# Self-attention scores contracted over 64 rows, two heads in the two row halves of TensorE

**Profiler page.** One profiled execution on the slowest core, in us unless ns is written; L12 is line 12 of the kernel. 1 busy time (PEld: TensorE's weight loads), 2 busy tenths in 40 slices (PEclk: granted clock), 3 DMA queues, 4 the chain that ended last, 5 costly groups with the idle time before them and its releaser, 6 DMA issues. The chain is left out here.

```text
span 1616.4 us, 22943 instructions
## 1 busy us (share of the span) xinstructions
PE 1268.1 (78%) x8402; PEld 602.9 (37%) x8402; DVE 1148.7 (71%) x2611; ACT 740.6 (46%) x1366; POOL 595.6 (37%) x285
## 2 busy tenths in 40 slices
PE   3789899999999767788889898989898885294234
PEld 2423233333333246434444444444444332172023
DVE  6588788788788057478676767778685751986777
ACT  2226677777777833112333243333333342316922
POOL 9100000000000003034756475656566696423634
PEclk9969999999999996888999899999999997596667
DMA  3550012031000032530403112131313001610001
GB/s 99 107 106 2 2 26 30 2 42 14 2 1 2 1 146 78 143 62 13 103 21 92 32 51 62 53 71 53 71 46 78 13 10 55 209 54 0 1 0 53
DMA packets 36615, 81.01 MB, mean 50 GB/s; under 512 B 5985, under 2 KB 16322, under 8 KB 36102
## 3 DMA queue, kind: packets, MB, share of 16 engines
q1 hardware_dynamic: 36310, 79.27, 18.8%
q0 software_dynamic: 192, 0.27, 0.2%
HBM read 51.33 MB, written 28.19 MB: 49 GB/s over the span
## 5 line engine op out<-in xcount | busy, mean ns | idle before, releaser
L1094 POOL TENSOR_TENSOR total<-total,xprobs 128x1410 f32<-128x1410 f32 (+12 forms) x160 | 398.0, 2488 | 287.8 <-ACT xprobs L1127 282.7
L1127 ACT ACTIVATE xprobs<-psum 128x193 f32<-128x193 f32 (+5 forms) x560 | 223.1, 428 | 441.6 <-PE psum L1268 220.5
L492 ACT ACTIVATE probs<-psum,c 128x512 f32<-128x512 f32 (+3 forms) x640 | 351.3, 624 | 153.2 <-PE psum L598 87.8
L1163 DVE CUSTOM_DVE_ANT_0 xjunk<-psum,contraction_rows 128x512 f16<-128x512 f32 (+3 forms) x448 | 239.7, 583 | 80.1 <-PE psum L1222 41.7
L519 DVE TENSOR_REDUCE mx<-psum 128x1 f32<-128x512 f32 x384 | 251.7, 685 | 50.1 <-PE psum L559 49.1
L559 PE MATMUL psum<-contraction_rows 128*128 128x512 f16 (+3 forms) x640 | 219.5, 363 | 12.3 <-PEq L184 8.6
L594 PE MATMUL psum<-contraction_rows 128*128 128x512 f16 (+3 forms) x640 | 211.4, 352 | 3.2 <-DMA contraction_rows<-shift_T_rows 3.2
L1249 PE MATMUL psum<-xprobs,v_st 128*64 128x193 f32 (+5 forms) x1120 | 188.8, 454 | 7.9 <-ACT xprobs L1127 7.6
L1217 PE MATMUL psum<-KHL,QHH 128*128 128x512 f16 (+3 forms) x448 | 149.7, 355 | 47.7 <-DVE xdense L1151 18.7
L1267 PE MATMUL psum<-QHH,KHL 128*128 128x193 f16 (+5 forms) x560 | 168.2, 306 | 2.6 <-ACT xprobs L1127 2.4
L1268 PE MATMUL psum<-contraction_rows,KM 128*128 128x193 f16 (+5 forms) x560 | 167.0, 303 | 0.0
(11 more groups left out here) (187 smaller groups left out, 1679.7 us busy)
## 6 DMA issues: line engine op xcount, KB each, us to landing
xdense_qk<-xdense SPq DMA_DIRECT2D x32, 400.2 KB, 4.0
contraction_rows<-dense_qk SPq DMA_DIRECT2D x32, 256.0 KB
QHH<-xdense_qk SPq DMA_DIRECT2D x16, 400.2 KB, 7.0
KHL<-xdense_qk SPq DMA_DIRECT2D x16, 400.2 KB, 6.9
at<-att_x SPq DMA_DIRECT2D x3, 2048.0 KB, 8.3
att_x<-att SPq DMA_DIRECT2D x8, 448.0 KB, 2.5
contraction_rows<-xdense_qk SPq DMA_DIRECT2D x8, 400.2 KB, 10.2
KM<-xdense_qk SPq DMA_DIRECT2D x8, 400.2 KB, 11.4
```

What stands on the lines that cost most here:

```text
L492: nc.scalar.activation(probs[:, i % SETS, j, q0:], s_ps(n)[:, q0:], ACT.Exp, bias=bias[:, kt - CT * c + CT * (NCH - 1), hh:hh + 1], scale= ...
L1094: nc.gpsimd.tensor_tensor(total[0:rows, c, :, q0:n], total[0:rows, c, :, q0:n], probs[0:rows, i % SETS, :, q0:n], ALU.add).then_inc(sum_do ...
L1127: nc.scalar.activation(probs[0:rows, i % SETS, h, lo:hi], s_ps(n)[0:rows, 0:hi - lo], ACT.Exp, scale=1.0 / XONE).then_inc(exp_done, 1)
L1163: nc.vector.tensor_tensor_reduce(out=junk[0:rows, n % RING, 0:keys], in0=bank[0:rows, 0:keys], in1=m.key_add[0:rows, k0:k0 + keys], scale= ...
```

**Timings so far.**

| | us |
|---|---|
| median of 3 runs | 1617.65 |
| lowest, highest | 1616.86, 1619.76 |
| span of the profiled execution | 1616.4 |
| PE, DVE, ACT, POOL busy | 1268.1, 1148.7, 740.6, 595.6 |

**Task.**

```python
q, k, v = heads(x @ Wq + bq), heads(x @ Wk + bk), heads(x @ Wv + bv)
scores = jnp.einsum('bhqd,bhkd->bhqk', q, k) * (1.0 / np.sqrt(hd)) + bias[None]
attn = jax.nn.softmax(scores, axis=-1)
out = jnp.einsum('bhqk,bhkd->bhqd', attn, v)
out = out.transpose(0, 2, 1, 3).reshape(B, S, D)
return out @ Wf + bf
...
x = _layernorm(x + _L0_attn_ref(x, ...), axis=-1)
x = _layernorm(x + _L0_xattn_ref(x, ctx_1024, mask_BxS2_bk0, ...), axis=-1)
x = _layernorm(x + _L0_ffn_ref(x, ...), axis=-1)
```

**Modification.** The contraction rows of a head become three products of parts (the low by low one is left out), 48 rows, and the two rows behind them, in 64 rows. Even heads lie on partitions 0 to 63, odd ones on 64 to 127. Score and maximum matmuls take one half each. The causal mask of a maximum, which VectorE added, is now added by TensorE in two matmuls of 64 contraction rows; that of a score takes two where it took one. Each bank still holds one head's matmul. The weighting comes after the third tile of a set, and the items of the maxima go through the heads innermost.

```diff
     for side, parts in ((m.Q4, (0, 0, 1)), (m.K4, (2, 3, 2))):        # was (0, 0, 1, 1), (2, 3, 2, 3)
+        for half in range(2):
+            for i, part in enumerate(parts):
+                at = HALF * half + HD * i
+                sp.dma_start(side[at:at + HD, par, :, :],
+                             d.dense[part, dt, heads, :].rearrange("(j h d) q -> h d j q", h=2, d=HD)[half]).then_inc(loaded, 16)
...
-    return 16 * 12 * n
+    return 16 * 16 * n
...
-        for j in range(GH):
-            for i in range(-(-keys // BANK)):
+        for i in range(-(-keys // BANK)):
+            for j in range(GH):
...
-                        sp.dma_start(m.Q4[ROW_R:ROW_R + 2, g % 2, :, CH * c:CH * c + CH],
-                                     d.shift_T[s % 2].rearrange("o (j t) q -> o j (t q)", j=GH)).then_inc(shift_in, 16)
+                        for half in range(2):
+                            at = HALF * half + ROW_R
+                            sp.dma_start(m.Q4[at:at + 2, g % 2, :, CH * c:CH * c + CH],
+                                         d.shift_T[s % 2].rearrange("o (j h t) q -> h o j (t q)", h=2, t=CT)[half]
+                                         ).then_inc(shift_in, 16)
...
-                        if k0 + keys == P * (CT * c + t + 1):
-
-                            nc.vector.tensor_tensor_reduce(
-                                out=junk[:, n % RING, 0:keys], in0=bank[:, 0:keys], in1=m.causal_add[:, BANK - keys:BANK],
-                                scale=1.0, scalar=-3.0e38, op0=ALU.add, op1=ALU.max,
-                                accum_out=mx[c][:, j, t, i:i + 1]).then_inc(aux_used, 1)
-                        else:
-                            nc.vector.reduce_max(mx[c][:, j, t, i:i + 1], bank[:, 0:keys], AX).then_inc(aux_used, 1)
+                        nc.vector.reduce_max(mx[c][:, j, t, i:i + 1], bank[:, 0:keys], AX).then_inc(aux_used, 1)
...
-                        last = nc.tensor.matmul(bank[:, 0:keys], m.Q4[:, g % 2, j, q:q + P], m.K4[:, g % 2, j, k0:k0 + keys],
-                                                start=True, stop=True)
+                        rows = slice(HALF * (j % 2), HALF * (j % 2) + HALF)
+                        last = nc.tensor.matmul(bank[:, 0:keys], m.Q4[rows, g % 2, j // 2, q:q + P],
+                                                m.K4[rows, g % 2, j // 2, k0:k0 + keys], start=True, stop=True)
+                        if k0 + keys == P * (CT * c + t + 1):
+
+                            at = keys - P
+                            for i, cut in enumerate((0, HALF)):
+                                last = nc.tensor.matmul(bank[:, at + cut:keys], big_half[rows, i, :],
+                                                        half_qk[rows, i, cut:], start=False, stop=True,
+                                                        skip_group_check=True)
...
-                    last = nc.tensor.matmul(s_ps(n)[:, q0:], m.K4[:, g % 2, j, P * kt:P * kt + P],
-                                            m.Q4[:, g % 2, j, CH * c + q0:CH * c + CH], start=True, stop=True)
+                    rows = slice(HALF * (j % 2), HALF * (j % 2) + HALF)
+                    last = nc.tensor.matmul(s_ps(n)[:, q0:], m.K4[rows, g % 2, j // 2, P * kt:P * kt + P],
+                                            m.Q4[rows, g % 2, j // 2, CH * c + q0:CH * c + CH], start=True, stop=True)
                     if kt >= CT * c:
 
-                        last = nc.tensor.matmul(s_ps(n)[:, q0:q0 + P], m.big_ident, m.tri_kq, start=False, stop=True,
-                                                skip_group_check=True)
+                        for i, width in enumerate((HALF, P)):
+                            last = nc.tensor.matmul(s_ps(n)[:, q0:q0 + width], big_half[rows, i, :],
+                                                    half_kq[rows, i, 0:width], start=False, stop=True,
+                                                    skip_group_check=True)
...
-                    if j == 1 and i:
+                    if j == 2 and i:
                         weigh(*sets[i - 1])
```

More of the change, by code:

```diff
@@ L38 @@
 SELF_ONE = WS * WS * 4.0
-ROW_R, ROW_ALIBI = 64, 65
+HALF = 64
+ROW_R = 48
 BIG = 16384.0
@@ L85, in constants @@
     f32["ident"] = np.eye(P, dtype=np.float32)
-    tri = np.zeros((P, BANK), np.float32)
-    tri[:, BANK - P:] = np.where(p[None, :] > p[:, None], BIG * NEG, 0.0)
-    f32["causal_add"] = tri
     f16 = {}
@@ L93, in constants @@
     f16["tri_qk"] = np.where(p[None, :] > p[:, None], NEG, 0.0)
[L95 to L98, removed]
+    r = p[:, None, None] % HALF + HALF * np.arange(2)[None, :, None]
+    f16["big_half"] = np.where(p[None, None, :] == r, BIG, 0.0).reshape(P, -1)
+    f16["half_kq"] = np.where(r > p[None, None, :], NEG, 0.0).reshape(P, -1)
+    f16["half_qk"] = np.where(p[None, None, :] > r, NEG, 0.0).reshape(P, -1)
+    rows = np.zeros((7 * GH, S))
+    for par in range(2):
+        rows[GH * (2 * par + 1):GH * (2 * par + 2)] = SELF_ONE * sl[GH * par:GH * par + GH, None]
+    rows[4 * GH:5 * GH] = SELF_ONE
+    rows[5 * GH:6 * GH] = np.arange(S)
     return f32, {k: v.astype(np.float16) for k, v in f16.items()}, rows.astype(np.float16)
@@ L124, in load_group_rows @@
     heads = slice(GH * HD * par, GH * HD * par + GH * HD)
[L125 to L132, removed]
+    for side, parts in ((m.Q4, (0, 0, 1)), (m.K4, (2, 3, 2))):
+        for half in range(2):
[3 more added lines that the diff above has]
+                             d.dense[part, dt, heads, :].rearrange("(j h d) q -> h d j q", h=2, d=HD)[half]).then_inc(loaded, 16)
+    for side, src in ((m.Q4, par), (m.K4, 2)):
+        for half in range(2):
+            at = HALF * half + ROW_R
+            sp.dma_start(side[at:at + 2, par, :, :],
+                         d.rows[2 * GH * src:2 * GH * src + 2 * GH, :].rearrange("(r j h) q -> h r j q", r=2, h=2)[half]
+                         ).then_inc(loaded, 16)
 def group_loaded(n):
-    return 16 * 12 * n
+    return 16 * 16 * n
 class Names:
@@ L195, in _ @@
                 for c in range(2):
-                    sp.dma_start(d.shift_T[c, 1], d.rows[4 * GH:4 * GH + CT * GH * P // S, :].rearrange(
+                    sp.dma_start(d.shift_T[c, 1], d.rows[6 * GH:6 * GH + CT * GH * P // S, :].rearrange(
                         "a (b q) -> (a b) q", q=P)).then_inc(rows_in, 16)
@@ L201, in _ @@
                 sp.wait_ge(dense_out, 64)
-                sp.wait_ge(padded, 2)
+                sp.wait_ge(padded, 4)
                 load_group_rows(sp, m, d, 0, m.group_in)
@@ L213, in _ @@
                 pool.dma_start(bf[:, :], d.bf.rearrange("(o n) -> o n", o=1).to_broadcast([P, D])).then_inc(b_in, 16)
[L215 to L219, removed]
+                for n, (side, at) in enumerate(((m.Q4, 32), (m.Q4, 96), (m.K4, 32), (m.K4, 96))):
+                    if n:
+                        pool.wait_ge(padded, n)
+                    nc.gpsimd.memset(side[at:at + 32, :, :, :].bitcast(F32), 0.0).then_inc(padded, 1)
+                pool.wait_ge(padded, 4)
                 nc.gpsimd.memset(m.v_stage[:, :, :, HD:], 0.0).then_inc(m.v_preset, 1)
@@ L402, in attend_self @@
     sets_until = lambda g, c: set_of[g, c, CT * (c + 1) - 1] + 1
-    RING, SETS = 3, 3
+    SRING, RING, SETS = 4, 3, 3
     with ExitStack() as ctx:
@@ L408, in attend_self @@
         o_sb = sb("o_sb", [P, 2, CH], F32)
-        junk = sb("junk", [P, RING, BANK], F16)
         mx = [sb(f"mx{c}", [P, GH, CT, c + 1], F32) for c in range(NCH)]
@@ L428, in attend_self @@
         v_ready = sem("v_ready")
-        s_ps = lambda n: m.psum[:, n % 4, :]
+        s_ps = lambda n: m.psum[:, n % SRING, :]
         o_ps = m.psum[:, 4, :]
@@ L450, in _ @@
                         sp.wait_ge(shift_out, 16 * (s + 1))
-                        sp.dma_start(m.Q4[ROW_R:ROW_R + 2, g % 2, :, CH * c:CH * c + CH],
-                                     d.shift_T[s % 2].rearrange("o (j t) q -> o j (t q)", j=GH)).then_inc(shift_in, 16)
-                        sp.wait_ge(shift_in, 16 * (s + 1))
+                        for half in range(2):
+                            at = HALF * half + ROW_R
+                            sp.dma_start(m.Q4[at:at + 2, g % 2, :, CH * c:CH * c + CH],
+                                         d.shift_T[s % 2].rearrange("o (j h t) q -> h o j (t q)", h=2, t=CT)[half]
+                                         ).then_inc(shift_in, 16)
+                        sp.wait_ge(shift_in, 32 * (s + 1))
                         if c == 1 and 1 <= g < G - 1:
@@ L531, in _ @@
                         if s >= 2:
-                            dve.wait_ge(shift_in, 16 * (s - 1))
+                            dve.wait_ge(shift_in, 32 * (s - 1))
                         nc.vector.tensor_copy(shift_T[:, s % 2, :], bank[0:GH * CT, 0:P // 2].bitcast(F16)).then_inc(aux_used, 1)
@@ L583, in weigh @@
                     last.then_inc(pv_done, 1)
-                for n, it in head:
-                    fill(n, it)
```

(30 more changed lines are left out.)

**Forecast.** The prediction took TensorE to bound self attention before the change, ScalarE and VectorE after it. 1617.65 us, less 43 in that stretch, plus 2 in the head, gave about 1577 us, range 1553 to 1603.

**Effect.** Run time went down by 2.8%.

The changed kernel takes 1571.89 us (median of 4 runs, 1569.35 to 1577.95) where the kernel before took 1618.61 us (1616.86 to 1619.76) beside it: ratio 0.9723 over the runs (the two medians alone give 0.9711), 95% interval 0.97 to 0.9747. The profiled execution spans 1568.8 us, 47.6 less than the 1616.4 of before.

What follows compares the result with a forecast made beforehand.

Steps and rivals of the forecast that it cites:

- TensorE set the pace of the stage: Self attention, 110 to 548 us: TensorE busy 404.28 of 438 us, a set of four tiles taking it 2.76 us.
- Eight score and maximum matmuls in the time of four: Each set in self attention: even and odd heads' matmuls overlap, eight costing about 0.9 us instead of about 1.75.
- a rival that halves might not meet in this order of work: Self attention: the two halves' matmuls don't overlap, TensorE stays the limit, about 1645 us; chance of slower 0.09.
- 768 added mask matmuls, up to 42 us of TensorE: Diagonal: 512 added mask matmuls for maxima, 256 for scores, about 42 us of TensorE, half of it if paired.
- ScalarE and VectorE become the limit, so the stretch loses 43 us: Self attention: a set takes 2.42 us instead of 2.76, the stretch about 395 us, 43 us less.
- the stretch that the forecast looked at: From 110 to 548 us of the kernel before, 438 us, taken as nearly all of self attention.
- The later weighting closes ScalarE's 0.32 us gaps where no maxima are left: Sets without maxima: weighting one tile later removes the 0.32 us that ScalarE idles at each set.
- The head loses 2 to 3 us to more transfers: Before 110 us, bound by VectorE and the rows' load: four more loads and the second shift transfer cost 2 to 3 us.
- The rival, that half-used rows lower the granted clock: Self attention: half-used rows lower TensorE's clock, so it stays the limit, about 1645 us; chance of slower 0.09.

**Why the total was right and its parts were not.**

The forecast was 1577 us; measured were 1572 us, against 1618 us for the kernel before. The cause of the measured 47 us is not one but four, each with a run that shows it. In the head (up to the first exponential): zero fills over half as many elements, 11.4 us (the kernel before with only its fills written as 32-bit elements took 1606.8 us instead of 1616.8), and a quarter less data in the loads of the contraction rows, 8.7 us at the first exponential (alone: 1607.9 instead of 1618.1); 3.1 us of the head's 23.2 stay unassigned (23.2 - 11.4 - 8.7), a smaller table of constants and other transfers of shifts being candidates that were not tried; another is the loads' form, as the same bytes in 8 loads to 64 partitions were there 2.8 us later than in 16 loads to 128. In the stage (first exponential to last division): weighting after the third tile of a set 12.4 us (the kernel before with that alone took 1606.0 us), the causal masks of the maxima on TensorE with the new order of heads -6.4 (with both and the later weighting, on 128 rows, the stage took 463.9 us instead of 457.5), the pairs of row halves 18.0 (463.9 to 446.0), together the 24.0 us of the trace. This is one way of adding them up: the parts are not independent, and a mark in a trace is good to about 1 us.

- **TensorE set the pace of the stage.** Only partly right. With everything but the halves TensorE was busy for 94% of the stage, and taking the halves shortened it by 18 us. But in the kernel before TensorE also waited, for exponentials above all: the weight loads of the weighting waited 44.7 us for them, and the later weighting alone, which takes no work away from TensorE, brought that to 29.2 and gave 12.4 us.
- **Eight score and maximum matmuls in the time of four.** This step held for about half of them. Where opposite halves meet they start 10 to 20 ns apart instead of 220, but only 664 of 1228 of these matmuls have such a partner; the forecast had all eight of a set paired, and named only as a rival that halves might not meet in this order of work.
- **768 added mask matmuls, up to 42 us of TensorE.** Not measured alone. The masks of the maxima in one added matmul each, of 128 rows, the new order of heads and plain reductions on VectorE made the stage 6.4 us longer together.
- **ScalarE and VectorE become the limit, so the stretch loses 43 us.** This step failed. The stage lost 24 us, from 470 to 446 (it lasts to 578 us, 30 us beyond the stretch that the forecast looked at), with ScalarE at 80% and VectorE at 77%. The engines still wait for each other in turn: the score matmuls' weight loads waited 116.5 us for exponentials and ScalarE 82 us for scores. Two things bear on it. Nearly half of the matmuls had no partner, though pairs alone don't decide: with the earlier weighting more of them, 756 of 1228, had one, and the stage was longer. And the weighting holds TensorE for about 1.0 us and waits for the fourth exponential of its set, and meanwhile ScalarE has only the scores that were issued ahead of it. With the weighting after the second tile that is two scores; its weight loads then waited 54.3 us for exponentials instead of 22.7, and the halves gained nothing: the stage took 477 us against 470 before, about 40 us of it at the lower clock. How the missing 19 us divide between the two is not shown. In a stretch at full clock halves and later weighting gave 1 us of 67 each alone and 3.5 together.
- **The later weighting closes ScalarE's 0.32 us gaps where no maxima are left.** Right: 61 exponentials ran without a gap. It was undervalued as a gain for the late sets only; in the changed kernel it is worth 27 us (1599 us without it), of which the clock can be at most some 20, an estimate from 40 us at half the clock.
- **The head loses 2 to 3 us to more transfers.** This step failed, by 26 us: the first exponential came 23.2 us earlier. The trace of the kernel before had it: two copies of VectorE of 13.87 us beside a fill of GpSimd of 13.75, and DMA engines full from 58 to 74 us while the first maximum, TensorE idle for 8.6 us ahead of it, waited for the rows until 78.6. The count of transfers was looked at, not their bytes, and the fills were not looked at; nor did the greater count do harm: the same bytes in 8 loads to 64 partitions were there 2.8 us later than in 16 to 128.
- **The rival, that half-used rows lower the granted clock.** Real, but hardly here. With all heads in one half the clock stayed at 1.2 GHz for the whole stage and the kernel took 1966 us; with the halves in pairs it was 2.4 GHz from 91 us to the stage's end but for some 3 us.

So 1577 us against 1572 measured is a total in which a gain that was too large by 19 us (43 for 24) and a head that was off by 26 nearly cancelled; that the total came out so near is luck.

**What to carry to other kernels.**

Taking work from the busiest engine gains little while an in-order queue waits in it: change where the wait stands together with the work, since the two were here worth 1 us each and 3.5 together in the same stretch of 67 us. Halves overlap only where the order of work brings opposite ones side by side, here for 664 of 1228 matmuls: count the pairs in the trace. A change of layout also moves loads and fills: count their bytes and elements, and look for engines that run beside them, ahead of the stage that the change is about. If matmuls use half of the contraction rows, pair them or leave them at 128 rows: half-used without a pair was the slowest by far in this kernel, 1966 us.

**What the hardware showed.**

The granted clock of TensorE stayed at 0.50 for 838 us when scores, maxima and masks used 64 rows of one half, though TensorE was busy for 98% of the time; it was 1.00 with 128 rows of which 62 held zeros, and 0.99 with the two halves in pairs. It also fell nine times between 110 and 530 us in the paired kernel with the early weighting; in the 10-us stretches with a fall TensorE was busy for 68 to 90% of the time, and others of the same busy time kept the full clock.

GpSimd's fill is paid by element: 16384 elements of 16 bits took 13.75 us, 8192 of 32 bits with the same bytes 6.92 us. While it goes on VectorE's copy of 16-bit elements in SBUF stands still: 12.70 us for one that starts during the fill, 13.87 us for two, where two took 1.76 us behind the shorter fills. The Trainium skill, "SBUF — State Buffer", section "SBUF: two separate sides", says that VectorE in its faster modes and GpSimd share a pair of ports and that the second fully blocks until the first ends. The trace agrees with the blocking, the copy ending at 31.9 us and the fill at 31.6; which port it was, it doesn't show. Two additions of VectorE that read one operand from PSUM took 1.29 us together during the same fill, 0.67 us for one after it: they did not stand still.
